# Passage from the shared expert to the routed experts prepared in the shared expert's last chunk

**Profiler page.** One profiled execution on the slowest core, in us unless ns is written; L12 is line 12 of the kernel. 1 busy time (PEld: TensorE's weight loads), 2 busy tenths in 40 slices (PEclk: granted clock), 3 DMA queues, 4 the chain that ended last, 5 costly groups with the idle time before them and its releaser, 6 DMA issues. The chain is left out here.

```text
span 2245.0 us, 35104 instructions
## 1 busy us (share of the span) xinstructions
PE 1885.5 (84%) x9947; PEld 1190.6 (53%) x9948; DVE 1263.4 (56%) x3069; ACT 821.8 (37%) x1372; POOL 687.6 (31%) x775
## 2 busy tenths in 40 slices
PE   4799988999889999898999867999999919999800
PEld 0555534655435555446555325777777718888700
DVE  3356666356565466673566537555555337575468
ACT  1335554255453255551455603222222104545400
POOL 0101115011133011160011245444444479060064
PEclk8789999899999899998999978999999959999955
DMA  6212232222404122312223051222222177554398
GB/s 214 69 41 52 51 85 68 57 57 57 114 1 115 24 56 57 100 55 68 57 57 72 5 188 61 92 94 87 93 89 85 61 236 252 172 186 150 132 330 299
DMA packets 108032, 232.38 MB, mean 104 GB/s; under 512 B 23512, under 2 KB 23512, under 8 KB 107884
## 3 DMA queue, kind: packets, MB, share of 16 engines
q1 hardware_dynamic: 84080, 171.87, 25.6%
q0 software_dynamic: 14848, 50.34, 6.4%
q10 hardware_dynamic: 8960, 8.41, 1.3%
HBM read 113.06 MB, written 67.17 MB: 80 GB/s over the span
## 5 line engine op out<-in xcount | busy, mean ns | idle before, releaser
L401 ACT ACTIVATE pr<-sc 128x1024 f32<-128x1024 f32 (+3 forms) x384 | 308.1, 811 | 264.7 <-PE sc L670 244.7
L325 POOL TENSOR_SCALAR_AFFINE_SELECT pr<-pr 128x256 f32<-128x256 f32 x256 | 105.7, 413 | 952.4 <-ACT pr L401 952.1
L690 PE MATMUL O<-pr,V 128*32 128x512 f32 (+3 forms) x3072 | 328.4, 501 | 14.5 <-ACT oD L413 14.5
L514 DVE TENSOR_REDUCE mx<-ring 128x1 f32<-128x512 f32 x256 | 169.6, 679 | 240.5 <-PE ring L645 238.9
L510 DVE CUSTOM_DVE_ANT_0 ring<-ring,mask 128x512 f32<-128x512 f32 (+3 forms) x512 | 240.9, 512 | 66.9 <-PE ring L645 64.7
L670 PE MATMUL sc<-stk 128*128 128x512 f32 (+3 forms) x768 | 244.6, 400 | 15.0 <-ACT pr L401 13.0
L670 PEld LDWEIGHTS sc<-stk 128*128 128x128 f32 x768 | 116.9, 191 | 255.3 <-ACT pr L401 153.0
L645 PE MATMUL ring<-stk 96*128 96x512 f32 (+3 forms) x768 | 216.2, 380 | 10.4 <-DVE mx L510 4.3
L645 PEld LDWEIGHTS ring<-stk 96*128 96x128 f32 x768 | 143.6, 201 | 57.6 <-DVE mx L510 19.1
L636 PE MATMUL ring<-hhi,whi 128*128 128x512 f32 x256 | 112.3, 439 | 26.6 <-DVE hlo L489 14.7
L539 DVE RECIPROCAL oD<-oD 128x128 f32<-128x128 f32 x128 | 117.7, 935 | 28.4 <-ACT oD L413 28.4
(11 more groups left out here) (246 smaller groups left out, 3779.0 us busy)
## 6 DMA issues: line engine op xcount, KB each, us to landing
stk<-st SPq DMA_DIRECT2D x384, 128.0 KB, 2.4
x_e<-xs SPq DMA_DIRECT2D x79, 256.0 KB, 2.6
ys<-y_e SPq DMA_DIRECT2D x79, 256.0 KB, 2.0
xt<-in_L_attn_x_dram ACTq DMA_DIRECT2D x16, 512.0 KB, 6.9
st<-in_L_attn_x_dram SPq DMA_DIRECT2D x32, 256.0 KB, 2.7
x1d<-pr SPq DMA_DIRECT2D x32, 256.0 KB, 2.0
xb<-x1d SPq DMA_DIRECT2D x32, 256.0 KB, 2.9
part<-y_sh SPq DMA_DIRECT2D x32, 256.0 KB, 2.0
```

Of the source, the lines that this page charges most:

```text
L325: nc.gpsimd.affine_select(out=t, in_=t, compare_op=ALU.is_ge, fill=0.0, base=0, pattern=[[0, 2], [1, P]], channel_multiplier=-1).then_inc( ...
L401: nc.scalar.activation(pr[:, g % PRB, :, off:], sc[g % 2][:, :, off:], ACT.Exp, scale=SCALE).then_inc(exp_done, 1)
L514: nc.vector.tensor_reduce(mx[:, heads[0]:heads[-1] + 1, qt, part], bank[:, 0:len(heads) * w].rearrange("p (e k) -> p e k", e=len(heads)), ...
L690: last = nc.tensor.matmul(O[row:row + 32, off:], V[:, col:col + DH], pr[:, g % PRB, e, off:], start=(i == 0), stop=(i == 4 * c + 3))
```

**Timings so far.**

| | before |
|---|---|
| median of 3 runs | 2240.82 us |
| profiled execution, its own time | 2246.83 us |
| profiled execution, span | 2245.0 us |
| PE busy | 1885.5 us (84%) |
| DVE busy | 1263.4 us (56%) |
| ACT busy | 821.8 us (37%) |
| POOL busy | 687.6 us (31%) |

**Computes.**

```python
x = x + ga * _L0_attn_ref(h, Wqkv, bqkv, Wo, bo)          # first half
h = _layernorm(x) * (1 + cb) + sb
x = x + gb * _L0_ffn_ref(h, ...)                            # second half

def _L0_ffn_ref(hidden_states, router_weight, e_bias, w_up, w_down, shared_up, shared_down):
    topk_indices, topk_weights = _router(x, router_weight, e_bias)   # 2 of 16, by groups of 4, with a bias per expert
    combine = zeros((T, 16)).at[arange(T)[:, None], topk_indices].add(topk_weights)
    h1 = einsum('th,ehi->tei', x, w_up)
    a = relu2(h1) * combine[:, :, None]
    routed = einsum('tei,eih->th', a, w_down)
    shared = relu2(hidden_states @ shared_up) @ shared_down
    return routed + shared
# the routing bias is drawn with a spread of 0.493, so the experts' token counts are uneven
```

**Patch.** In the last chunk of the shared phase (`b is None`), VectorE now makes the tables in four pieces after the squares of hidden blocks 2 to 5, TensorE transposes them between the first two down products, VectorE copies them and moves the rows after the second scaled output tile, and SyncE stores the zero rows as soon as the counts are known. GpSimd issues the loads of the weights of experts 0, 1 and 2 before the low parts of hidden blocks 1 to 3, splits expert 0 before it adds the first output tile, and issues expert 3's load before the second. The weight ring gives a slot only to experts that have tokens, by their rank among them, so GpSimd reads slot and release count from tables for experts 1 to 15. To make room, shared-phase buffers lie differently and the ring's memory is laid over those that are free by then.

```diff
 (shared phase, SyncE)
             def chunk(q, par, b):
                 more = not isinstance(q, int)
+                if not more and q == NCH - 1:
+                    sp.wait_ge(pads_known, 1)
+                    for e in range(E):
+                        row = sp.value_load(K.padi[0:1, e:e + 1], min_val=e * REGION, max_val=e * REGION + T)
+                        sp.dma_start(K.xs[bass.ds(row, P), :], zero[:, :]).then_inc(padded, 16)
                 for j in range(TPC):
                     sp.wait_ge(y_ready, q * TPC + j + 1 + PRIMED)
...
 (shared phase, GpSimd)
                 for m in range(FC):
+                    if b is None and 1 <= m <= RAW:
+                        fetch_weights(nc, K, m - 1)
                     low(q, m)
...
                 for j in range(TPC):
+                    if b is None and j < EARLY:
+                        pool.wait_ge(K.raw_in[j], 32)
+                        split_high(nc, K, j, 0)
+                        split_low(nc, K, j, 0)
+                    if b is None and EARLY <= j < 2 * EARLY:
+                        pool.wait_ge(K.w_ready, 2 * (j - EARLY) + 2)
+                        fetch_weights(nc, K, j - EARLY + RAW)
...
 (shared phase, VectorE)
+            def place_tiles():
...
+                table(ts(pick, ntile, 1.0, None, ALU.min))
+                table(nc.vector.tensor_tensor_scan(rank_e, ones_e, pick, 0.0, ALU.mult, ALU.add))
+                table(tt(rank_e, rank_e, pick, ALU.subtract))
...
                     square(q, m)
                     if m == 1:
                         place_rows(q, par)
+                    if b is None and m == 2:
+                        count_tiles()
+                    if b is None and m == 3:
+                        place_tiles()
+                    if b is None and m == 4:
+                        find_tiles()
+                    if b is None and m == 5:
+                        list_tiles()
...
                 scaled(q, par, 1)
+                if b is None:
+                    copy_tables()
+                    move_rows()
                 scaled(q, par, 2)
...
 (shared phase, TensorE)
                 down(q, 0)
                 if b is not None:
                     router(q + 1, 1 - par)
+                else:
+                    pe.wait_ge(in_columns, 1)
+                    for n in range(3):
+                        last = nc.tensor.transpose(tp[0][0:1, n, 0:NET], rowf[0:NET, 2 + n:3 + n], K.ident[0:NET, 0:NET])
+                    last.then_inc(in_rows, 1)
                 down(q, 1, range(FC // 2))
...
+EARLY = 1
 (expert phase, SyncE)
             sp.sem_inc(d_done, PRIMED)
-            sp.wait_ge(tables, 1)
-            sp.wait_ge(zeroed, 1)
-            for e in range(E):
-                row = sp.value_load(padi[0:1, e:e + 1], min_val=e * REGION, max_val=e * REGION + T)
-                sp.dma_start(K.xs[bass.ds(row, P), :], zero[:, :]).then_inc(padded, 16)
-            sp.wait_ge(padded, 16 * E)
...
 (expert phase, GpSimd)
-            for e in range(RAW):
-                fetch(e)
-            for e in range(E):
-                if e == WR:
-                    pool.wait_ge(tables, 1)
-                split(e)
-                if e + RAW < E:
-                    pool.wait_ge(w_ready, 2 * e + 2)
-                    fetch(e + RAW)
+            for e in range(EARLY, E):
+                pool.wait_ge(K.raw_in[e % RAW], (e // RAW + 1) * 32)
+                done = pool.value_load(endi[0:1, e:e + 1], min_val=1, max_val=NET + 1)
+                pool.wait_ge(d_done, done)
+                apart(pool)
+                slot = pool.value_load(K.wslot[0:1, e:e + 1], min_val=0, max_val=(WR - 1) * SLOT)
+                pool.wait_ge(K.w_ready, 2 * e)
+                split_high(nc, K, e, slot)
+                split_low(nc, K, e, slot)
+                if e + RAW < E:
+                    pool.wait_ge(K.w_ready, 2 * e + 2)
+                    fetch_weights(nc, K, e + RAW)
```

More of the change, by code:

```diff
@@ L786, with fetch_weights, slot_views, split_high @@
 ROWS = DUMMY + P
+AHEAD = 3
+XR = 4
+WR = 8
+RAW = 3
+WX = KC * EI
+WN = WX + EC * D
+SLOT = 2 * WX
+assert WX == EC * D
+def fetch_weights(nc, K, e):
+    z = e % RAW
+    nc.gpsimd.dma_start(K.raw[:, z, 0:WX].rearrange("p (k n) -> p k n", k=KC),
+                        K.wup[e, :, :].rearrange("(k p) n -> p k n", p=P)).then_inc(K.raw_in[z], 16)
+    nc.gpsimd.dma_start(K.raw[:, z, WX:WN].rearrange("p (k n) -> p k n", k=EC),
+                        K.wdn[e, :, :].rearrange("(k p) n -> p k n", p=P)).then_inc(K.raw_in[z], 16)
+def slot_views(K, slot):
+    up = K.wup_s[:, bass.ds(slot, SLOT)].rearrange("p (k h n) -> p k h n", k=KC, h=2)
+    dn = K.wdn_s[:, bass.ds(slot, SLOT)].rearrange("p (k h n) -> p k h n", k=EC, h=2)
+    return up, dn
+def split_high(nc, K, e, slot):
+    z = e % RAW
+    up, dn = slot_views(K, slot)
+    nc.gpsimd.tensor_copy(up[:, :, 0, :], K.raw[:, z, 0:WX].rearrange("p (k n) -> p k n", k=KC)).then_inc(K.whi_ready, 1)
+    nc.gpsimd.tensor_copy(dn[:, :, 0, :], K.raw[:, z, WX:WN].rearrange("p (k n) -> p k n", k=EC)).then_inc(K.whi_ready, 1)
+def split_low(nc, K, e, slot):
+    z = e % RAW
+    up, dn = slot_views(K, slot)
+    nc.gpsimd.wait_ge(K.whi_ready, 2 * e + 2)
+    nc.gpsimd.tensor_tensor(up[:, :, 1, :], K.raw[:, z, 0:WX].rearrange("p (k n) -> p k n", k=KC),
+                            up[:, :, 0, :].bitcast(mybir.dt.float32), mybir.AluOpType.subtract).then_inc(K.w_ready, 1)
+    nc.gpsimd.tensor_tensor(dn[:, :, 1, :], K.raw[:, z, WX:WN].rearrange("p (k n) -> p k n", k=EC),
+                            dn[:, :, 0, :].bitcast(mybir.dt.float32), mybir.AluOpType.subtract).then_inc(K.w_ready, 1)
 def shared_phase(nc, K):
@@ L797, in shared_phase @@
         sem = lambda n: ctx.enter_context(nc.semaphore(n))
-        xb = sb("xb", [P, 2, TPC, D])
-        h2 = sb("h2", [P, 2, TPC, D])
+        xb, h2 = [None, None], [None, None]
+        for par in range(2):
+            xb[par], h2[par] = sb(f"xb{par}", [P, TPC, D]), sb(f"h2_{par}", [P, TPC, D])
+        ahi = sb("ahi", [P, FC, CH], f32r)
+        alo = sb("alo", [P, FC, CH], f32r)
+        dn_own = sb("dn_own", [P, FC - 2, D])
+        turned = sb("turned", [P, 2, 2, KC, CH], f32r)
+        thi, tlo = turned[:, :, 0, :, :], turned[:, :, 1, :, :]
         bc = sb("bc", [P, 2, 3, D])
@@ L844, in shared_phase @@
         y_out = [sem(f"y_out{i}") for i in range(2)]
+        K.rwhi = sb("rwhi", [P, KC, E], f32r)
+        K.rwlo = sb("rwlo", [P, KC, E], f32r)
+        K.ebias = sb("ebias", [P, E])
+        K.order = sb("order", [P, E])
+        K.region = sb("region", [P, E])
+        K.gtri = sb("gtri", [P, NG, NG])
+        K.tri = sb("tri", [P, P], bf16)
+        K.ones = sb("ones", [P, P], bf16)
+        kf, jf, ef = sb("kf", [P, NTILE]), sb("jf", [P, 1]), sb("ef", [P, E])
+        k_i, j_i, e_i = (sq[:, 0, at:at + n].bitcast(mybir.dt.int32) for at, n in ((0, NTILE), (NTILE, 1), (2 * NTILE, E)))
+        scratch = bc[:, 0, :, :].rearrange("p a d -> p (a d)")
+        more = scratch[:, 0:E * NTILE].rearrange("p (e k) -> p e k", k=NTILE)
+        mine = scratch[:, 0:2 * NTILE * E].rearrange("p (n e) -> p n e", e=E)
+        own = scratch[:, 2 * NTILE * E:]
+        ntile, ones_e, ends, starts, base, inside, other, padf, order_e, shift, rowf, rank_e, slot_e, pick = (own[:, n * E:(n + 1) * E] for n in range(14))
+        moved = own[:, 14 * E:14 * E + 2 * NTILE]
+        gone = scratch[:, 0:E * E].rearrange("p (e f) -> p e f", f=E)
         rw_raw = relu[0:E, 0, :]
         zero = sb("zero", [P, D])
-        dn_own = sb("dn_own", [P, FC - 2, D])
-        up_raw = [(slice(0, 2), xb[:, 1, :, :].rearrange("p j d -> p (j d)").rearrange("p (k n) -> p k n", k=2)),
-                  (slice(2, 4), h2[:, 1, :, :].rearrange("p j d -> p (j d)").rearrange("p (k n) -> p k n", k=2))]
+        up_raw = [(slice(0, 2), xb[1][:, :, :].rearrange("p j d -> p (j d)").rearrange("p (k n) -> p k n", k=2)),
+                  (slice(2, 4), h2[1][:, :, :].rearrange("p j d -> p (j d)").rearrange("p (k n) -> p k n", k=2))]
         dn_raw = [(slice(0, FC - 2), dn_own[:, :, :]), (slice(FC - 2, FC), y[:, :, :])]
@@ L907, in _ @@
             sp.wait_ge(zero_out, 16)
+            sp.wait_ge(padded, 16 * E)
             for i in range(2):
@@ L949, in chunk @@
                     pool.wait_ge(y_scaled, q * TPC + j + 1 + PRIMED)
-                    nc.gpsimd.tensor_tensor(y[:, j % 2, :], y[:, j % 2, :], xb[:, par, j, :], ALU.add).then_inc(y_ready, 1)
+                    nc.gpsimd.tensor_tensor(y[:, j % 2, :], y[:, j % 2, :], xb[par][:, j, :], ALU.add).then_inc(y_ready, 1)
             def first():
+                nc.gpsimd.iota(k_i, pattern=[[P, NTILE]], base=0, channel_multiplier=0).then_inc(iotas, 1)
+                nc.gpsimd.iota(j_i, pattern=[[1, 1]], base=0, channel_multiplier=1).then_inc(iotas, 1)
+                nc.gpsimd.iota(e_i, pattern=[[1, E]], base=0, channel_multiplier=0).then_inc(iotas, 1)
```

(143 more changed lines are left out.)

39 lines of the change are left out of this document (6 added, 33 removed).

**Outcome.** Run time went down by 1.6%.

| | before | after |
|---|---|---|
| median | 2242.17 us of 4 runs | 2207.48 us of 4 runs (2204.96 to 2207.95) |
| ratio to before | | 0.9842, 95% interval 0.9824 to 0.9859 |
| profiled execution, its own time | 2246.83 us | 2204.96 us |
| profiled execution, span | 2245.0 us | 2203.2 us |

The change saves 34.7 us by the medians. The two profiled executions lie 41.8 us apart, since the one of before was among the slower of its kernel and the one of after the fastest of its own. The traces are read here for places, and the medians for the total.

A forecast was written before the change was run, and what follows sets the result against it. The prediction took SyncE's chain of tables, zero-row stores and first row load to bound the border: 32.5 less 2.5 (last chunk) less 3 (weights) is 27 us, so 2214 us, 8 in 10 between 2206 and 2230.

The forecast's parts named there:

- The first load 32.5 us earlier: Border to the expert phase: first row load at 1808 instead of 1840.56, taking 32.5 us off the path.
- What the last chunk gives back: Last shared chunk: GpSimd's loads and split and VectorE's row moves push the last store by 2 to 3 us.
- Weights, 3 us: Start of expert phase: expert 3, split near 1835, may hold its tiles up to 9 us; 3 us put on it.
- 1817: Start of expert phase: the time in us near which TensorE could start, with expert 0 ready.
- the lead of 30 us: Expert phase before the change: splits, 8.5 us apart, were said to be 30 us ahead of TensorE.
- The ring: Expert phase, weight slots by rank: changes little, as splits are far ahead again after expert 3's many tiles; no size given.

**Why the prediction was nearly right, and where it missed.**

**The main cause.** At the border between shared and expert phase TensorE waited for a chain that ended in SyncE's queue: 9.2 us of tables on VectorE, 18.9 us of issuing sixteen zero-row stores, 5.5 us of landing, and only then the first row load. The change moves tables and stores into the last shared chunk, where SyncE has little else to do, and the stretch from the last shared output to the first expert product falls from 47.7 to 13.6 us. With only the zero-row stores put back at the border the kernel took 2235.54 us, where the kernel before takes 2245.21 and the change, by its ratio, 2209.7: 26 us of the 34.7 come back. The share of the tables is read from the rows; no run put them back alone.

**The first load 32.5 us earlier.** The forecast put the first row load about 1 us behind the opening of the expert phase instead of 33.5, and left the 7.3 us from there to the first product as they were. Counted from the last shared addition the load went out 8.3 us later instead of 40.4, so 32.1 us left the path: right, by the reading of one queue's rows. The product then followed in 5.3 us, not 7.3, which the forecast did not have: the first rows reached TensorE 2.7 us after the issue (1806.37 to 1809.07) instead of 4.7 (1840.56 to 1845.28). No run tests why. In the trace of the kernel before:

```profile
1845.28 2.00 PE L1615 MATMUL tx<-ident,x_e 128*128 128x128 f32 x8 [30.66 <-DMA x_e<-xs]
```


**What the last chunk gives back.** Forecast: the last store 2 to 3 us later, because GpSimd issues six loads and splits an expert, and VectorE moves rows, before the last outputs. The size was off, and the split and the moved rows were not the cause. With no expert split there the chunk was as long (71.5 against 72.0 us), and TensorE did not wait for the moved rows. TensorE's down products set the end of the chunk, and they wait for GpSimd's low parts, which wait for VectorE's squares. In the timelines of VectorE (DVE), ScalarE (ACT) and TensorE (PE) after the change:

```profile
1759.07 0.68 DVE L1303 TENSOR_TENSOR sq<-relu 128x512 f32<-128x512 f32 x1
...
1765.68 0.69 DVE L1303 TENSOR_TENSOR sq<-relu 128x512 f32<-128x512 f32 x1 [0.28 <-issue]
...
1766.41 0.63 ACT L1091 ACTIVATE ahi<-sq 128x512 fp32r<-128x512 f32 x1 [3.78 <-DVE sq L1303]
...
1771.38 0.50 PE L1434 MATMUL dn<-dnhi,ahi 128*128 128x512 f32 x1 [0.55 <-POOL alo L995]
...
1774.08 0.50 PE L1434 MATMUL dn<-dnhi,ahi 128*128 128x512 f32 x1 [1.74 <-POOL alo L995]
...
1777.79 0.79 PE L1434 MATMUL dn<-dnhi,ahi 128*128 128x512 f32 x1 [2.75 <-POOL alo L995]
```

and before it:

```profile
1764.75 0.69 DVE L1136 TENSOR_TENSOR sq<-relu 128x512 f32<-128x512 f32 x1 [2.12 <-ACT relu L1006]
1767.56 0.69 DVE L1136 TENSOR_TENSOR sq<-relu 128x512 f32<-128x512 f32 x1 [2.12 <-ACT relu L1006]
...
1781.62 0.50 PE L1252 MATMUL dn<-dnhi,ahi 128*128 128x512 f32 x1 [1.40 <-POOL alo L925]
```

Two squares lie 6.6 us apart instead of 2.8, PE waits 5.0 us in all (1.4 before), and the granted clock falls to the lower level of 1.2 GHz for the products that follow, as the windows show, after and then before (busy us of PE, PEld, DVE, ACT and POOL with counts, then the clock as a share of 2.4 GHz, the DMA share and GB/s):

```profile
1777.50:1782.00 4.50, 4.21 (x12) 3.23 (x13) 0.69 (x1) 0.00 (x0) 4.03 (x5) 0.50 0.93 346
1775.00:1785.00 10.00, 7.25 (x26) 5.70 (x26) 0.69 (x1) 0.00 (x0) 9.12 (x9) 0.66 0.70 261
```

```profile
1775.00:1785.00 10.00, 8.60 (x38) 6.62 (x37) 1.39 (x2) 1.75 (x3) 8.49 (x9) 1.00 0.33 123
```

There nine products and three transposes took 4.4 us, with 0.43 us from one product to the next where they ran without a break; at the 0.23 us of full clock the nine take about 2. So the chunk, counted from the first output of the chunk ahead of it to the last, grew by 5.0 us, or 6.3 against the kernel before with its buffers at the new places (65.7 us). The Trainium skill, "TensorE: Matmul & The Clock Gate", section "What's actually happening", has a state of 1.2 GHz and one of 2.4 GHz; the trace agrees, with 0.50 in this stretch and 1.00 in the windows from 1770 to 1775 and from 1782 to 1785 us. Taking one suspect away did not cure the stretch: with three of the four table steps moved behind the squares PE still waited 3.8 us for low parts (and then 7.8 us for the tables, 2214.79 us in all), and with the three experts' loads taken off GpSimd it still waited 4.8 us (2208.89 us, no gain). So the table steps are enough when GpSimd does not issue the loads, the traffic being the same; what makes the 3.8 us without them, the loads, the scatters or the count step that stayed, is open.

**Weights, 3 us.** The forecast knew that expert 3 is long and that it is split last of four, and left open how many tiles come before it. There are seven, all of expert 0. Expert 3's split ends at 1832.3 us and its first tile is taken up at 1832.88, about half a microsecond off its pace of 3.45 us for a tile, and TensorE loses 0.3 us of it. Even that is not shown to be the weights: VectorE was held by a step that takes 0.42 us elsewhere.

```profile
1830.56 2.07 DVE L1646 SCALAR_TENSOR_TENSOR a_e<-h_e 128x256 f32<-128x256 f32 x1
```

The term was at most 0.5 us, not 3. Two of its numbers were off as well: the first load at 1808 and 7.3 us behind it give a start of 1815.3, not 1817 (measured: 1811.67), and the lead of 30 us before the change was 26.4 (expert 0 was split by 1821.44, the first product came at 1847.85). The margin is thin: with no expert split early the kernel took 2218.34 us, 8.6 us more, 3.1 of them at the first product and 5.2 later, most of it at expert 3.

**The ring.** "Changes little" held. With ring slots given by the expert's number again GpSimd waited 31.6 us, no tile waited for it, and the kernel took 2210.75 us against the 2209.7, the same within the interval.

**The term that was missing.** The forecast had no term for the moved buffers. The kernel before with nothing but the new places took 2239.35 us against 2245.21, ratio 0.997 (0.9955 to 0.9985). The shared phase's up products follow each other a little faster, 0.5 us in 96 of them, which makes about 4 us in the eight chunks as an estimate. This is 5.9 of the 34.7 us, with an interval from 3 to 10.

Put together from the parts: 34.1 at the border, and 5.9 from the layout, less 6.3 for the stretched chunk and 0.5 for the weights, is 33.2 us; measured are 34.7. The forecast of 27 us was short by the layout (5.9), by the weights (2.5) and by 1.6 at the border, and had too small a payment in the last chunk (2.5 instead of 6.3). What is left, and the 3.7 us of the combine phase in the two traces, stays unassigned. That 2207.5 us lay inside the stated 2206 to 2230 is in part luck: had the last chunk cost what was forecast, the layout that nobody had counted would have brought the time to about 2204.

**What to carry to other kernels.**

At a border where all engines join, look at which queue acts first for the next phase, and count what stands in that queue ahead of its first useful transfer: here sixteen stores that needed only the counts. Work moved ahead of a border is free for an engine only if nothing waits for it there; before squeezing steps between two links of a chain (the square, its high part, its low part, the product), compare their length with the idle time of one round: here VectorE was idle for 2.1 us between two squares, and the longest piece of table steps took about 6. And when a change re-lays buffers, run the old kernel with the new places alone before the whole gain is put down to the idea.

**What the runs showed of the hardware.**

- Products of one shape, at the same granted clock, depended on where their operands lie in SBUF: 23.57 us for 96 of them with the old places, 23.05 with the new, in each of three chunks; the kernel before with nothing changed but the places has 23.05 too.
- A VectorE step of 0.16 us took up to 2.55 us while GpSimd split weights, and then ended with GpSimd's instruction. The Trainium skill, "SBUF — State Buffer", section "SBUF: two separate sides", has the two engines share one pair of ports that one of them holds for a whole instruction while the other waits; the trace agrees for VectorE's steps with two inputs in SBUF, in that they end within 0.1 us of GpSimd's. Steps with one input were held as well: in the kernel after the change a cast of 16 elements took 1.20 us and ended at 1759.15, GpSimd's low part at 1759.12.
- SyncE's queue issued sixteen stores of 256 KB in 18.5 us at the border and in 20.5 us in the last chunk, beside 3 MB of weight loads and the scatters, when the DMA engines moved up to 411 GB/s. The issue itself grew by 2 us in a queue whose next store was not due before 1788.30.
